# Low parts of six of nine convolution streams made by ScalarE's negative and an accumulating DMA

## What was changed

For streams 1, 3, 4, 5, 7 and 8 VectorE no longer subtracts. It writes the stream to a place of its own; ScalarE rounds it to `Dhi` and then writes minus the same stream, rounded, into `Dlo` (a copy with scale -1, two instructions a stream); a DMA that GpSimd issues adds the stream to `Dlo`. Streams 0, 2 and 6 stay as they were. Streams 1, 3, 4 and 5 share one place, `D_early`, which lies on the second half of the sums' region, the place of `Y0`; streams 7 and 8 have one each in the region of the even taps. The two tap DMAs of a group are issued with a low part's DMA between them.

```diff
+        D_early = Region(nc, f.sums.end + 4 * DC * 2 * H2, STREAM_BYTES).sb("D_early", [P, 2 * DC, 2, PQ])
+        D_late = [Region(nc, f.even.end + k * STREAM_BYTES, STREAM_BYTES).sb(f"D_late{k}", [P, 2 * DC, 2, PQ]) for k in range(2)]
...
+        LO_BY_DMA = [1, 3, 4, 5, 7, 8]
+
+        def stream_place(k):
+            if k not in LO_BY_DMA:
+                return Dt[:, k % SLOTS]
+            return D_early[:] if k < 6 else D_late[k - 7][:]
...
+                def low_d(k):                                    # GpSimd
+
+                    pool.wait_ge(mh, LO_BY_DMA.index(k) + 1)
+                    pool.dma_start(Dlo[:, k % SLOTS, :, :, 0:DW], stream_place(k)[:, :, :, 0:DW].bitcast(F32R),
+                                   accum_op=ALU.add).then_inc(dd, 16)
...
-                sum_taps(1)
+                low_d(1)
+                low_d(3)
+                sum_taps(1, 0)
+                low_d(4)
+                sum_taps(1, 1)
+                low_d(5)
                 for co in range(DC):
                     for b in range(B):
                         pool.wait_ge(yb, B * co + b + 1)
                         pool.dma_start(y[:, co, b, :], xlo[:, b, co, :].bitcast(F32), accum_op=ALU.add).then_inc(yi, 16)
-                sum_taps(2)
+                sum_taps(2, 0)
+                low_d(7)
+                sum_taps(2, 1)
+                low_d(8)
...
-                        nc.scalar.copy(Dhi[:, a, ch, :, 0:DW], Dt[:, a, ch, :, 0:DW]).then_inc(dh, 1)
+                        nc.scalar.copy(Dhi[:, a, ch, :, 0:DW], stream_place(k)[:, ch, :, 0:DW]).then_inc(dh, 1)
+                    if k in LO_BY_DMA:
+                        for i in range(DC):
+                            ch = slice(2 * i, 2 * i + 2)
+                            ins = nc.scalar.activation(Dlo[:, a, ch, :, 0:DW], stream_place(k)[:, ch, :, 0:DW], ACT.Copy, scale=-1.0)
+                        ins.then_inc(mh, 1)
...
                 def stream(k):                                   # VectorE
 
                     c, j, a = PS[k // 3], k % 3, k % SLOTS
-                    to = Dt[:, a]
+                    to = stream_place(k)
+                    if k == 1:
+                        v.wait_ge(x_st, X1_STORES)
+                    elif k in LO_BY_DMA and k < 6:
+                        v.wait_ge(dd, 16 * LO_BY_DMA.index(k))
+                    elif k in LO_BY_DMA:
+                        v.wait_ge(wo, 8)
...
                     if n == 2:                                   # VectorE, sums(n)
                         v.wait_ge(mr0, 2 * DC)
+                    if n == 4:
+                        v.wait_ge(dd, 16 * 4)
...
-                for k in range(1, SLOTS):
-                    low_d(k)
+                low_d(2)
...
-                    if n in STREAM_AT:
+                    if n in STREAM_AT and STREAM_AT[n] not in LO_BY_DMA:
                         low_d(STREAM_AT[n])
...
-                        pe.wait_ge(dl, DC * k + ci + 1)
+                        if k in LO_BY_DMA:
+                            pe.wait_ge(dd, 16 * LO_BY_DMA.index(k) + 16)
+                        else:
+                            pe.wait_ge(dl, DC * [0, 2, 6].index(k) + ci + 1)
```

More of the change, by code:

```diff
@@ L132, in whole_program @@
         Dlo = Region(nc, f.stream_lo[0].end, SLOTS * STREAM_BYTES).sb("Dlo", [P, SLOTS, 2 * DC, 2, PQ], F32R)
-        f.sums = region(2 * 4 * DC * 2 * H2)
+        f.sums = region(2 * 4 * DC * 2 * H2 + 128)
         sums_place = Region(nc, f.sums.end, 2 * 4 * DC * 2 * H2)
+        D_early = Region(nc, f.sums.end + 4 * DC * 2 * H2, STREAM_BYTES).sb("D_early", [P, 2 * DC, 2, PQ])
+        D_late = [Region(nc, f.even.end + k * STREAM_BYTES, STREAM_BYTES).sb(f"D_late{k}", [P, 2 * DC, 2, PQ]) for k in range(2)]
         M0 = sums_place.sb("M0", [P, DC, 2, H2])
@@ L233, in whole_program @@
         dl = m.sem("D_lo_ready")
+        mh = m.sem("minus_D_hi_ready")
+        dd = m.sem("D_lo_by_dma")
         c2 = m.sem("conv2_multiplied")
@@ L303, in whole_program @@
         f.NS, f.ND, f.pY, f.pT, f.pH = NS, ND, pY, pT, pH
+        f.lo_by_dma, f.LO_BY_DMA = dd, 16 * len(LO_BY_DMA)
         f.taps_split, f.multiplied, f.streams, f.y_added, f.y_ready = wo, c2, dr, ya, yr
@@ L358, in rstd_of, with sum_taps @@
                     nc.gpsimd.tensor_tensor(offset[at], negmean[at], rstd[at], ALU.mult).then_inc(rst, 1)
-                def sum_taps(a):
+                def sum_taps(a, second):
                     c = PS[a]
[L363 to L366, removed]
+                    if second:
+                        pool.wait_ge(ts, 32 * a - 16)
+                    else:
+                        pool.wait_ge(wo, 4 * a + 1)
+                    pool.dma_start(taps(c, 0), taps(c, 1 + second), accum_op=ALU.add).then_inc(ts, 16)
+                def low_d(k):
+                    pool.wait_ge(mh, LO_BY_DMA.index(k) + 1)
+                    pool.dma_start(Dlo[:, k % SLOTS, :, :, 0:DW], stream_place(k)[:, :, :, 0:DW].bitcast(F32R),
+                                   accum_op=ALU.add).then_inc(dd, 16)
                 nodes_early, nodes_late = nodes_gpsimd(pool)
@@ L1336, in hi_msg @@
                 act.wait_ge(f.taps_split, 8)
+                act.wait_ge(f.lo_by_dma, f.LO_BY_DMA)
             act.wait_ge(mg_t, 4 * b + k + 1)
```

## The computation

```python
x = layernorm(x + L0(x, adj))                       # small group network on 25 nodes
xc = transpose(x)                                   # 256 channels x 1024 nodes, 2 graphs a core
h = relu(bn1(conv1d(xc, conv1_w)))                  # width 1
h = bn2(conv1d(h, conv2_w, pad=8))                  # 17 taps, 256 x 256: the stage of the change
x_conv = relu(h + xc)
A = exp(-dist(x)) * adj ; x_nmp = A @ relu(x @ w_msg + b)
x = layernorm(x + gru([x_conv, x_nmp], x))
```

## Baseline

| | |
|---|---|
| Time, median of 3 runs | 385.21 us (385.01 to 385.99) |
| The profiled execution's own time | 388.71 us |
| Its span, slowest core (all cores) | 386.9 us (379.2 to 386.9) |
| TensorE busy | 352.3 us, 91% |
| VectorE busy | 300.9 us, 78% |
| ScalarE busy | 146.2 us, 38% |
| GpSimd busy | 88.5 us, 23% |
| Low parts of the streams on VectorE (L633) | 18 instructions, 21.4 us |

### One profiled run, no edit

How to read it: one execution, slowest core, us unless ns; L and a number is a source line. 1 busy time by engine, 2 the same in 40 slices (tenths; PEclk the granted TensorE clock), 3 DMA queues, 4 the chain that set the end, 5 groups by cost and what they waited for, 6 DMA issues and landing times.

```text
span 386.9 us, 4519 instructions; the slowest of 8 cores (379.2 to 386.9 us)
## 1 busy us (share of the span) xinstructions
PE 352.3 (91%) x1565; PEld 269.9 (70%) x1565; DVE 300.9 (78%) x504; ACT 146.2 (38%) x245; POOL 88.5 (23%) x92
## 2 busy tenths in 40 slices
PE   2989966988999999979999799999999989999992
PEld 0455765866888888648876477688787767778882
DVE  1428658898987788899989977788787787786885
ACT  1367835263337133420356614314423423422211
POOL 0122000000113002100135735111313443530242
PEclk9999957787888888878889999999999999999997
DMA  7999940000088605504445411201312221010110
GB/s 202 262 322 288 296 179 2 0 0 2 27 117 145 119 1 81 81 2 115 183 132 193 135 60 42 80 16 41 109 43 81 83 81 55 16 41 27 42 42 27
DMA packets 23247, 36.49 MB, mean 94 GB/s; under 512 B 2328, under 2 KB 15064, under 8 KB 23224
## 3 DMA queue, kind: packets, MB, share of 16 engines
q1 hardware_dynamic: 19224, 30.88, 25.7%
q0 software_dynamic: 3712, 5.24, 8.5%
q10 hardware_dynamic: 288, 0.08, 0.1%
HBM read 26.76 MB, written 4.19 MB: 80 GB/s over the span
## 4 chain that ended last, share of the span: by engine, by line
PE 53%; DVE 26%; issue 9%; ACT 4%; DMA 4%; SPq 2%; POOL 1%; POOLq 0%; DVEq 0%; ACTq 0%
PE f_pY L83 35%; PE f_pT L83 6%; DVE Dlo L633 4%; DMA w<-in_l_w 4%; PE f_pH L83 3%; PE f_pY L939 2%; ACT E L1348 2%; PE f_pH L1643 2%; DVE res L1533 2%; DVE outt L1548 2%; DVE E L1492 1%; DVE rz L1506 1%; PE f_pY L948 1%; DVE y L734 1%; PE f_pT L1622 1%
## 5 line engine op out<-in xcount | busy, mean ns | idle before, releaser
L83 PE MATMUL f_pY<-Dhi,whi 128*128 128x512 f32 x140 | 62.9, 449 | 7.1 <-DVE Dlo L633 3.7
L83 PE MATMUL f_pY<-Dlo,whi 128*128 128x512 f32 x140 | 61.9, 442 | 0.0
L83 PE MATMUL f_pY<-Dhi,wlo 128*128 128x512 f32 x140 | 61.8, 442 | 0.0
L1280 POOL TENSOR_TENSOR Alo<-E,Ahi 128x512 fp32r<-128x512 f32 x32 | 44.4, 1391 | 56.3 <-ACT Ahi L1359 56.3
L1492 DVE TENSOR_TENSOR E<-E,adj 128x512 f32<-128x512 f32 x32 | 29.7, 932 | 20.2 <-ACT E L1348 20.1
L83 PEld LDWEIGHTS f_pY<-Dhi,whi 128*128 128x128 f32 x140 | 31.5, 225 | 15.5 <-issue 5.4
L467 ACT CAST Dhi<-Dt 128x1036 fp32r<-128x1036 f32 x18 | 18.3, 1057 | 49.0 <-DVE Dt L690 21.2
L83 PEld LDWEIGHTS f_pY<-Dlo,whi 128*128 128x128 f32 x140 | 31.6, 226 | 6.2
L83 PEld LDWEIGHTS f_pY<-Dhi,wlo 128*128 128x128 f32 x140 | 31.3, 224 | 6.6
L1383 ACT ACTIVATE th<-rz 128x512 f32<-128x512 f32 x16 | 10.1, 634 | 57.6 <-DVE rz L1506 57.6
L83 PE MATMUL f_pY<-Ahi,msgh 128*128 128x512 f32 x64 | 26.3, 411 | 0.5 <-POOL Alo L1280 0.5
(11 more groups left out here) (236 smaller groups left out, 833.1 us busy)
## 6 DMA issues: line engine op xcount, KB each, us to landing
adj<-in_adjT SPq DMA_DIRECT2D x32, 256.0 KB, 2.7
w<-in_l_w SPq DMA_DIRECT2D x10, 512.0 KB, 11.6
even<-in_conv_w SPq DMA_DIRECT2D x2, 1152.0 KB, 19.2
x<-in_x SPq DMA_DIRECT2D x4, 512.0 KB, 17.4
odd<-in_conv_w SPq DMA_DIRECT2D x2, 1024.0 KB, 19.6
y<-xlo POOLq DMA_DIRECT2D x4, 512.0 KB, 6.6
n_x<-x_scratch SPq DMA_DIRECT2D x16, 128.0 KB, 2.3
out<-outt SPq DMA_DIRECT2D x16, 128.0 KB, 1.9
```

The costliest lines, as they stand in the source:

```text
L83: last = nc.tensor.matmul(out, a, b, start=start and k == 0, stop=stop and k == len(steps) - 1)
L1280: nc.gpsimd.tensor_tensor(Alo[:, a], E[:, n % 4], Ahi[:, a].bitcast(F32), ALU.subtract).then_inc(alo_r, 1)
```

## Expected

TensorE was taken to bound the stage. Sum 6 starting 16 us late, less 2.5 us of row-product wait and perhaps 3 us from a lighter VectorE and higher clock, left about 10 us: 395 us, range 388 to 402.

## Measured

Slower: a run takes 6.2% more time than it did.

The changed kernel takes 409.31 us (median of 4 runs, 408.2 to 415.0) against 385.11 us before (median of 4). The ratio is 1.062, with a 95% interval of 1.0591 to 1.0649: slower by 24 us.

What follows compares the result with a forecast made beforehand.

Steps and rivals of the forecast that it cites:

- The direction: Whole kernel: slower, at a chance of 0.91; within 0.3% 0.04, faster by over 0.3% 0.05.
- the first mechanism: Streams 1, 3, 4 and 5 wait in turn for one place, 15.3 us a round; streams 4 and 5 are read 9.8 us apart.
- how late sum 6 starts: Convolution: low taps of sum 6 come only at 144 us, behind sum 4's addition to Y0; sum 6 is 16 us late.
- the wait ahead of the row products: TensorE's wait of 2.5 us there was to come back as a gain.
- the gain through a lighter VectorE and a higher clock: Perhaps 3 us more won back, through VectorE's lighter load and a higher granted clock after the idle stretch.
- The DMA's time: DMA of one stream's low part: 9 us for 1,036 KB, estimated from tap DMAs of 7.3 us for 768 KB.
- The forecast's one case for a kernel that is not slower: A DMA landing in some 4 us: rounds of about 10 us, both VectorE waits gone, about 383 us.
- Sum 2's start: Stream 1 lands at about 90 us; sum 2 begins some 1.5 us late, its 3.4 us wait not shortened.

## Afterwards

### Why the prediction was wrong

The forecast was 395 us, 10 us slower, in a range of 388 to 402. The kernel took 409.31 us, 24 us slower. The direction and the first mechanism were right. Three terms of the sum were not: how late sum 6 starts was sized too small, the wait ahead of the row products grew where it was to vanish, and the gain through a lighter VectorE and a higher clock did not come.

In what follows, sum n is one of the twelve sums of the convolution (n from 0), 36 matmuls each; a stream is one of the nine inputs that they read, and Y0 is a place to which VectorE adds finished sums; the row products are the matmuls of the node stage between sums 9 and 10 that read `ss`; the taps are combined by two tap DMAs a group, in GpSimd's queue; ScalarE rounds them to high taps and VectorE then makes the low taps, which a sum needs before it starts.

**The main cause, as measured.** The larger part of the 24 us comes from the one place that streams 1, 3, 4 and 5 share. They go through it one after another, and each round lasts 16.1 us (2.4 of forming the stream, 2 of rounding, 2 of the negative, 9.4 of DMA, the rest short gaps). The place lies on Y0, so VectorE can't add sum 4 to Y0 before stream 5 has landed, and the low taps of sum 6 are next in its order. TensorE stands idle 16.9 us ahead of sum 6, out of 25.1 us by which its waits up to the row products grew on core 5. With stream 5 alone given back to VectorE the kernel took 399.87 us, 1.033 of before instead of 1.062: 11 of the 24 us hang on one stream of six. With streams 3, 4 and 5 in a place off Y0 the wait ahead of sum 6 fell to 9.5 us, so 7.4 us of it are due to where the place lies. The rest is the round of stream 5, whose rounding and negative stand ahead of sum 6's high taps in ScalarE's order. With stream 5 given back, so that its round is gone, 6.1 us of wait were left, most of it for a tap DMA that followed stream 4's DMA in the queue.

**The DMA's time: right.** It was put at 9 us for 1,036 KB, from 7.3 us for 768 KB; it took 9.4. In proportion to the bytes it would have been 9.8; the forecast took off some of it without saying why. The Trainium skill, page "DMA: Bandwidth & Descriptors", section "Anatomy of one DMA — SWDGE (gpsimd) path", gives about 2 us plus the bytes at 436 GB/s, which would be an estimate of 4.4 us here. The trace disagrees: accumulating DMAs within the core's memory took 9.4 us for 1,036 KB and 7.2 for 768 KB, and the measurement decides. The forecast's one case for a kernel that is not slower was a DMA that lands in some 4 us, and it did not come.

**The start of sum 6: right on the core that was read, too small for the kernel.** The forecast let streams 3, 4 and 5 land at about 110, 126 and 141 us and sum 6 start at 144 instead of 128.2, 16 us late. On core 5 they landed at 108.9, 125.0 and 141.0, and sum 6 started at 144.03. But core 5 is one of four cores that had a low clock in the profile before, 0.79 of full speed in sums 2 to 5. On cores 0, 1, 6 and 7, at 0.94 to 1.00 in the same stretch (88 to 128 us), sum 6 started 59.0 to 59.9 us after sum 0, not 62.9. In the changed kernel it starts 79.6 to 79.9 us after sum 0 on all eight cores, whatever their clock, as the rounds set it. So on the cores whose clock is the usual one of the kernel before it is 19.9 to 20.6 us late. Some 4 us of the 14 that the forecast missed are here, in a reading of the rows before and not in the mechanism.

**The wait for the row products: this step failed.** The forecast said that the 2.5 us wait for the row products comes back. It grew to 7.4 us on core 5, where the row products started 20.1 us late (188.57 instead of 168.49) and 13.5 were forecast. From sum 6 to the row products cores 0, 1, 6 and 7 needed 3.4 to 4.3 us more than before. The forecast gave no term to the sharing of one queue by all of GpSimd's accumulating DMAs. The second tap DMA of the last group is issued 1.4 us behind stream 7's DMA and takes 13.0 us instead of 7.2. ScalarE makes the high taps of sum 10 only then; VectorE waits 8.7 us for them, and the rows' input `ss` is behind them in its order. With this tap DMA issued first (and `ss` cleared early, so that the clearing does not wait) TensorE's wait was 2.8 us, the row products started 5.3 to 5.5 us earlier than in the change on all eight cores (118.6 to 119.1 us after sum 0), and the kernel took 404.83 us in the one execution that can be compared, 1.051 of before. With streams 7 and 8 given back to VectorE the tap DMA took 7.2 us again, the wait was 4.5 us, as on three cores of the kernel before, and the kernel took 1.054 of before.

The Trainium skill, same page, section "SWDGE vs HWDGE vs iDMA", says that accumulation during a DMA is had only from GpSimd's software path and that one software queue is allocated. The trace agrees: the DMAs that GpSimd issues are all in one row, 11.61 MB instead of 5.24, and tap DMAs take 13 us where they follow a stream's.

**The 3 us through a lighter VectorE and a higher clock: they did not come.** No row stood behind this term. On core 5 the granted clock between 88 and 128 us did rise, from 0.79 to 0.95, and sums 2 to 5 needed 35.7 us of matmuls instead of 39.3. But core 0 had 1.00 in this stretch before and 0.94 in the changed kernel, core 1 0.95 and 0.94. Core 5's rise is therefore that of a core with a low clock before, and not shown to be an effect of the change. Over the whole span, in the executions compared, the mean clock of a core was 0.947 to 0.973 before and 0.916 to 0.944 in the changed kernel: lower, not higher. A faster TensorE would have gained nothing ahead of sum 6 in any case, since the rounds fix that start.

The terms then add up on cores 0, 1, 6 and 7: about 20 us late at sum 6 where 16 were forecast, 4 us more up to the row products where 2.5 were to come back, and nothing for the 3 us, together 24. From the row products to the end these cores took 218.5 to 219.2 us before, and cores 0 to 5 of the changed kernel 218.5 to 219.9.

**Sum 2's start: right.** The forecast was about 1.5 us late, and that the wait ahead of sum 2 is not shortened. Sum 2 started 23.8 us after sum 0 before and 25.2 to 25.3 us in the changed kernel, 1.5 us late on all eight cores. The wait itself grew on every core, from 2.3 to 5.3 us before to 3.9 to 6.8 us; its size depends on how fast the core's matmuls ahead of it were. On core 5 it ends when stream 1's DMA lands.

What the runs leave: with streams 1, 3 and 4 alone by DMA the kernel still took 1.023 of before, 9 us. On cores 0, 1, 6 and 7 sum 6 then started 6.9 to 7.4 us later than before and the row products 8.0 to 8.3 us later. No variant with a DMA in this loop came out even. How the 9 us divide over the three streams was not measured, and a place of its own for each of streams 3, 4 and 5 was not tried.

### What to carry to other kernels

Work moved from a busy engine to a DMA is paid in latency: here 2.4 us of VectorE became 2 us of ScalarE and 9.4 us of DMA. A round of 16.1 us through one buffer can't keep up with sums that need its streams 9.8 us apart or less, so write the round out, with every later writer of the same bytes in it. Then list what else goes through the same queue and who is next in program order behind each wait: a DMA of 7.2 us that follows a larger one took 13 us, and the wait reached TensorE through two engines. A swap on a full queue can move the wait to its other user, as it did with stream 4. And look at the clock of every core before a start time is taken from one: here the slowest core's row before, at 0.79, made the change look 4 us cheaper than it is on the cores at 0.94 to 1.00.

### What the runs showed that was not expected

Accumulating DMAs within SBUF took steady times when no other was close ahead in the queue: 7.2 us for 768 KB and 9.4 for 1,036 KB. The difference, 2.2 us for 268 KB, gives an estimate of about 125 GB/s for what is added. The four DMAs of the early streams in the change took 9.2 to 9.4 us on core 2. With streams 1, 3 and 4 alone by DMA, the one for stream 4, issued 1.9 us behind a tap DMA, took 12.2 us. The four DMAs of 512 KB that add to `y`, in the same queue, took 10.8 to 15.6 us on core 2 instead of 4.6 to 9.6; TensorE did not wait for them.

TensorE's granted clock in one and the same stretch differed more between cores than between the kernels. Columns: stretch, then busy time of TensorE, its weight loads, VectorE, ScalarE and GpSimd, the clock, the DMA share and GB/s. The kernel before, core 5 and then core 0:

```profile
88.00:128.00 40.00, 39.18 (x145) 32.52 (x146) 33.03 (x32) 16.55 (x17) 6.55 (x6) 0.79 0.48 82
```

```profile
88.00:128.00 40.00, 40.00 (x174) 32.21 (x173) 35.30 (x35) 16.69 (x17) 6.55 (x6) 1.00 0.57 99
```

The changed kernel, core 5 and then core 0:

```profile
88.00:128.00 40.00, 35.71 (x144) 27.89 (x144) 20.61 (x21) 12.76 (x15) 6.00 (x4) 0.95 0.66 100
```

```profile
88.00:128.00 40.00, 36.12 (x144) 28.34 (x144) 19.56 (x20) 13.69 (x16) 6.00 (x4) 0.94 0.66 99
```

Read on core 5 alone, less dense work seems to raise the clock; read on core 0, it fell. In this stretch the changed kernel's cores all got through 144 matmuls or fewer, since the rounds of the DMA set the pace.
